# Paged attention's own keys: one float32 product replaced by three float32r products of high parts and rests

## The edit

The projection copies each unit of values out of PSUM twice, once plain (into `roped`) and once rounded to float32r; GpSimd subtracts, and both parts are stored. `load_own_values` loads both. VectorE makes the spread probabilities in two parts as well: the rounded blocks by one operation of 512 columns, the rests by four of 32 rows and 128 columns. TensorE makes three float32r products in place of one float32 product. The spread blocks keep one buffer for each part, so that `spread_own` waits for the group before.

```diff
-        m.v_dram = scratch("v_dram", [2, B, HALF, S, D])
+        m.v_dram = scratch("v_dram", [2, B, 2 * HALF, S, D])
...
-        m.vg = gathered.enter_context(nc.sbuf_tensor("gathered_values", [P, 2, KT * HALF * D + D], F32, side="right"))
+        m.vg = gathered.enter_context(nc.sbuf_tensor("gathered_values", [P, 2, KT * HALF * D], F32, side="right"))
+        m.own_v = gathered.enter_context(nc.sbuf_tensor("own_values", [P, 2, 2, D], F32, side="right"))
...
 def load_own_values(pool, m, n, half):
-    pool.dma_start(own_value_block(m, half),
-                   m.v_dram[half, bass.ds(n, 1), :, :, :].rearrange("o h s d -> (o h s) d")).then_inc(m.v_in[half], 16)
+    pool.dma_start(exact(m.own_v[:, half, :, :]),
+                   exact(m.v_dram[half, bass.ds(n, 1), :, :, :].rearrange("o (a h) s d -> (o h s) a d", a=2))).then_inc(m.v_in[half], 16)
...
-                sp.wait_ge(released, u + 1 + LEAD)
+                sp.wait_ge(v_split, u + 1)
                 for b in range(BPT):
                     sp.dma_start(m.v_dram[u // TILES, (u % TILES) * BPT + b, :, :, :].rearrange("h s d -> s h d"),
-                                 stage_v[b * S:(b + 1) * S, u % RING, :].rearrange("s (h d) -> s h d", h=HALF)).then_inc(v_out[u % RING], 16)
+                                 stage_v[b * S:(b + 1) * S, u % RING, :, :].rearrange("s a (h d) -> s (a h) d", h=HALF)).then_inc(v_out[u % RING], 16)
...
+            for u in range(VU):
+                pool.wait_ge(released, u + 1 + LEAD)
+                nc.gpsimd.tensor_tensor(exact(stage_v[:, u % RING, 1, :]), roped[:, u % RING, :], stage_v[:, u % RING, 0, :],
+                                        ALU.subtract).then_inc(v_split, 1)
+            pool.wait_ge(v_split, VU)
...
-                nc.scalar.activation(stage_v[:, u % RING, :], bank(m, u % RING), ACT.Copy).then_inc(released, 1)
+                nc.scalar.activation(roped[:, u % RING, :], bank(m, u % RING), ACT.Copy)
+                nc.scalar.activation(exact(stage_v[:, u % RING, 0, :]), bank(m, u % RING), ACT.Copy).then_inc(released, 1)
...
             def output_own(g, i):
                 pe.wait_ge(own_spread, g + 1 + LEAD)
-                nc.tensor.matmul(out_bank(i), own_value_block(m, i % 2), own_t[:, i % 2, :], start=False, stop=True,
-                                 skip_group_check=True).then_inc(group_summed, 1)
+                for v, p in ((0, 0), (0, 1), (1, 0)):
+                    ins = nc.tensor.matmul(out_bank(i), exact(m.own_v[:, i % 2, v, :]), exact(own_t[:, p, :]), start=False, stop=(v == 1),
+                                           skip_group_check=True)
+                ins.then_inc(group_summed, 1)
...
+            link(nc.vector.memset(own_t[:, 1, :], 0.0))
...
             def spread_own(g, i):
                 dve.wait_ge(own_turned, g + 1 + LEAD)
-                dve.wait_ge(group_summed, g + 1 - 2 + LEAD)
-                nc.vector.tensor_tensor(own_t[:, i % 2, :].rearrange("p (h n) -> p h n", h=HALF),
+                dve.wait_ge(group_summed, g + LEAD)
+                apart(dve, m)
+                nc.vector.tensor_tensor(exact(own_t[:, 0, :].rearrange("p (h n) -> p h n", h=HALF)),
                                         own_bank().unsqueeze(1).broadcast_to([P, HALF, P]),
-                                        own_rows.unsqueeze(2).broadcast_to([P, HALF, P]), ALU.mult).then_inc(own_spread, 1)
+                                        own_rows.unsqueeze(2).broadcast_to([P, HALF, P]), ALU.mult).then_inc(own_high, 1)
+                dve.wait_ge(own_high, g + 1 + LEAD)
+                for h in range(HALF):
+                    rows, cols = slice(h * S, (h + 1) * S), slice(h * P, (h + 1) * P)
+                    ins = nc.vector.tensor_tensor(exact(own_t[rows, 1, cols]), own_bank()[rows, :], own_t[rows, 0, cols], ALU.subtract)
+                ins.then_inc(own_spread, 1)
```

More of the change, by code:

```diff
@@ L239, in value_block @@
     return m.vg[:, half, k * HALF * D:(k + 1) * HALF * D]
-def own_value_block(m, half):
-    return m.vg[:, half, KT * HALF * D:KT * HALF * D + D]
 def gather_block(pool, t, m, half, k):
@@ L295, in project_all @@
     raw, roped = region("raw", [RING, 512]), region("roped", [RING, 512])
-    stage_q, stage_v = region("stage_q", [RING, 512]), region("stage_v", [RING, 512])
+    stage_q, stage_v = region("stage_q", [RING, 512]), region("stage_v", [RING, 2, 512])
     prod_s, junk = region("prod_s", [2, 512]), region("junk", [512])
@@ L324, in project_all @@
     staged = sem("staged")
+    v_split = sem("v_split")
     m.q_out = q_out = [sem(f"q_out{i}") for i in range(RING)]
@@ L693, in attend_pages @@
     own_turned = sem("own_turned")
-    own_spread = sem("own_spread")
+    own_high, own_spread = sem("own_high"), sem("own_spread")
     group_summed = sem("group_summed")
@@ L825, in _ @@
         def _(dve):
-            for s in (maxed, biased, inverted, normed, own_spread):
+            for s in (maxed, biased, inverted, normed, own_high, own_spread):
                 dve.sem_inc(s, LEAD)
```

## The program it belongs to

```python
q = rope(rmsnorm(x @ Wq.T)); k = rope(rmsnorm(x @ Wk.T)); v = x @ Wv.T
k_all = jnp.concatenate([k_cache[block_table], k], axis=1)
v_all = jnp.concatenate([v_cache[block_table], v], axis=1)
scores = jnp.einsum('bqhd,bkhd->bhqk', q, k_all) * SCALE
scores = jnp.where(valid[:, None, None, :], scores, -1e+30)
probs = jax.nn.softmax(scores, axis=-1)
o = jnp.einsum('bhqk,bkhd->bqhd', probs, v_all)
cond = jnp.einsum('bse,de->bsd', o.reshape(bsz, seqlen, HQ * D), Wo)
...
```

## Where the time went without the edit

| | us |
|---|---|
| time, median of 3 runs | 1448.34 (1448.17 to 1449.66) |
| profiled execution, its own time | 1449.27 |
| its span in the trace | 1447.5 |
| TensorE matmuls busy | 1368.3 (95%) |
| TensorE weight loads busy | 1116.3 (77%) |
| VectorE busy | 955.1 (66%) |
| ScalarE busy | 819.8 (57%) |
| GpSimd busy | 754.5 (52%) |
| own keys' product (L798), 128 passes | 0.594 each, 337.4 to 993.1 |

### One profiled run, no edit

One profiled execution on the slowest core, in us unless ns is written; L12 is line 12 of the kernel. 1 busy time (PEld: TensorE's weight loads), 2 busy tenths in 40 slices (PEclk: granted clock), 3 DMA queues, 4 the chain that ended last, 5 costly groups with the idle time before them and its releaser, 6 DMA issues. The chain is left out here.

```text
span 1447.5 us, 30485 instructions
## 1 busy us (share of the span) xinstructions
PE 1368.3 (95%) x8272; PEld 1116.3 (77%) x8272; DVE 955.1 (66%) x2588; ACT 819.8 (57%) x2122; POOL 754.5 (52%) x970
## 2 busy tenths in 40 slices
PE   7999999989999999999999999998989988999698
PEld 6878888868888888888878788887868865666496
DVE  4678878857666766676766676676960027888427
ACT  4689999866556655665655566655322325445312
POOL 1277777884555555555555565654756631212022
PEclk9999999989999999999999999999999999999899
DMA  7543434356787788888888888882111150000441
GB/s 225 146 146 109 138 112 116 123 149 198 229 249 226 239 241 246 236 246 234 244 232 234 241 236 246 237 245 63 45 44 44 51 196 3 0 0 0 131 153 58
DMA packets 246425, 228.39 MB, mean 158 GB/s; under 512 B 29200, under 2 KB 209584, under 8 KB 244592
## 3 DMA queue, kind: packets, MB, share of 16 engines
q1 hardware_dynamic: 216080, 134.70, 32.0%
q0 software_dynamic: 30304, 93.20, 21.4%
HBM read 200.44 MB, written 27.34 MB: 157 GB/s over the span
## 5 line engine op out<-in xcount | busy, mean ns | idle before, releaser
L249 POOL DMA_INDIRECT gathered_values<-in_v,idx_now x256 | 260.7, 1018 | 115.2 <-issue 60.2
L860 DVE CUSTOM_DVE_ANT_0 wk<-psum,wk 128x544 f32<-128x544 f32 x256 | 185.4, 724 | 187.9 <-PE psum L772 180.6
L891 ACT ACTIVATE wk<-psum 128x512 f32<-128x512 f32 x256 | 152.9, 597 | 242.8 <-PE psum L778 241.6
L792 PE MATMUL psum<-wk,gathered_values 128*128 128x128 f32 x2048 | 271.2, 275 | 3.5 <-DMA gathered_values<-v_dram 2.3
L792 PEld LDWEIGHTS psum<-wk,gathered_values 128*128 128x128 f32 x2048 | 248.8, 192 | 5.2 <-DMA gathered_values<-v_dram 3.4
L414 POOL TENSOR_SCALAR roped<-raw,wk 128x128 f32<-128x128 f32 x320 | 192.3, 618 | 96.7 <-DVE raw L596 96.4
L885 ACT ACTIVATE wk<-wk,small 128x544 f32<-128x544 f32 x256 | 191.7, 749 | 28.3 <-DVE small L864 4.1
L771 PE MATMUL psum<-gathered_keys,qb 128*128 128x288 f32 x512 | 172.0, 418 | 17.2 <-DMA gathered_keys<-in_kT 12.4
L628 PE MATMUL psum<-w_high,x_high 128*128 128x512 f32 x384 | 157.7, 411 | 9.1 <-DVE w_low L537 9.1
L778 PE MATMUL psum<-ident,wk 128*128 128x128 f32 x1024 | 154.3, 273 | 0.6 <-DVE wk L840 0.6
L772 PE MATMUL psum<-gathered_keys,qb 128*128 128x256 f32 x512 | 153.2, 381 | 0.0
(11 more groups left out here) (253 smaller groups left out, 2558.4 us busy)
## 6 DMA issues: line engine op xcount, KB each, us to landing
gathered_keys<-in_kT SPq DMA_DIRECT2D x1024, 64.0 KB
q_dram<-stage_q SPq DMA_DIRECT2D x64, 256.0 KB, 2.3
qb<-q_dram POOLq DMA_DIRECT2D x64, 256.0 KB
gathered_values<-in_w SPq DMA_DIRECT2D x11, 1024.0 KB, 5.7
wo_raw<-in_wo SPq DMA_DIRECT2D x32, 256.0 KB, 2.7
big<-lag_dram SPq DMA_DIRECT2D x32, 256.0 KB, 5.2
v_dram<-stage_v SPq DMA_DIRECT2D x64, 64.0 KB, 1.8
k_dram<-stage_q SPq DMA_DIRECT2D x16, 256.0 KB, 2.5
```

What stands on the lines that cost most here:

```text
L249: pool.indirect_dma_start(out=value_block(m, half, k), out_offset=None, in_=t["v"].rearrange("a g k n -> (a g k) n"), in_offset=bass.Indir ...
L792: ins = nc.tensor.matmul(out_bank(j // HALF)[:, r * P:(r + 1) * P], value_block(m, slot, k)[:, r * D:(r + 1) * D], probs_t[:, j % 2, k * P ...
L860: nc.vector.tensor_tensor_reduce(out=masked[:, j % 2, :], in0=scores_bank(j), in1=mask[:, j // HK, :], scale=1.0, scalar=-3.0e38, op0=ALU. ...
L891: nc.scalar.activation(probs_t[:, j % 2, :], turned_bank(), ACT.Copy).then_inc(p_copied, 1)
```

## A guess before measuring

The prediction took TensorE to set the pace in the attention over pages. It summed 1448 + 5 (attention) + 1 (projection) = 1454 us and forecast 1453.5 us, 8 times in 10 between 1438 and 1468.

## On the chip

The kernel now needs 1.7% more time.

| | before | after |
|---|---|---|
| time, median of 6 runs each | 1449.0 us | 1472.7 us (1470.51 to 1479.12) |
| ratio, 95% interval | | 1.0166 [1.0148, 1.0184] |
| span of the profiled execution | 1447.5 us | 1471.1 us |
| weight load of the first own product starts | 337.3 us | 347.0 us |
| ... of the last one | 992.7 us | 1017.0 us |

The account below looks back on a forecast made before the run.

Parts of the forecast that it names:

- The product's gain: Attention, TensorE: three float32r passes take 0.68 us instead of 0.86, saving 0.18 us 64 times, 11.5 us.
- VectorE's chain: Attention: subtractions and wait take 0.9 us against 0.67 slack; transposes wait 0.23 us; 64 groups end about 5 us later.
- The larger load: Attention: second half of own values, 64 KB a group, beside a DMA busy eight tenths of the time, costs nothing.
- The projection: 16 units: second ScalarE copy (0.6 us each), GpSimd subtraction, twice the bytes stored; ScalarE has some idle time, so 1 us.
- The way to the other side: Attention: subtractions overlap under 0.6 us or transposes mostly have more room; 11.5 us come whole, 1437 us; faster 0.3.

## Afterwards

### Why the prediction missed

The forecast was 1453.5 us with a range up to 1468; the change took 1472.7 us for 1449.0, so it is slower, as said, by four to five times as much. The main cause of the measured outcome is the four subtractions that VectorE now makes ahead of each own product, which waits for the last of them in every group. Without them the attention took 654.8 us for 670.0, and the ratio to the kernel before fell from 1.0166 to 1.0095: 10 to 15 us. The rest comes from the new projection (with everything else old, a ratio of 1.0054, some 8 us) and the larger load of own values (5 us by itself, up to 10 beside the new projection). The faster product gives back about 10 us.

**The product's gain, forecast 11.5 us: nearly right.** Three float32r passes were to take 0.18 us a group less than the float32 product. From the start of the last pass over cached values to the first scores behind the own product 0.97 us pass in the kernel before, and 0.81 with three float32r products and no subtractions: 0.16 a group, 10 us in all. The attention as a whole shows 8.6 us (663.4 to 654.8), and the ratios 0.25%, which is within their intervals.

**VectorE's chain, forecast at 16.5 us: near in size by luck, as the wait stands elsewhere.** The prediction put the subtractions and a wait at 0.9 us a group. The spread would then end at 713.18, just before the own product loads at 713.22, so that only the transposes behind it waited, 0.23 us a group; the whole gain of 11.5 would be lost and 5 us more. (Its own terms, 0.23 less 0.18, give 3 us.) Measured, the work behind the spread takes 1.2 us: the subtractions start 0.30 us apart, where 0.2 was estimated from an operation of 32 columns on SBUF, and these have 128 columns and read PSUM. So the own product itself waits, a step that the prediction did not have: the stretch of 0.81 us becomes 1.17 in the mean, 0.36 a group and some 23 us in all, and the transposes add 1 to 2. TensorE made some of it good, which the prediction ruled out: with the subtractions it waited 12.2 us for keys ahead of the scores, without them 18.2. What is left is 15.2 us by the traces and 10 by the ratios. With 1.2 in place of 0.9 the prediction's own sum would have given some 19 us more on top. The Trainium skill, "VectorE: DVE Perf Modes", section on the TRN2 errata, gives a fixed cost for each instruction, 120 cycles and one per element from PSUM at 0.96 GHz; an estimate by it is 0.26 us for such a subtraction, nearer to the 0.30 seen than 0.2 was.

**The larger load, forecast at nothing: a step that failed in the attention.** The prediction read a DMA busy in eight tenths of the time as one with room. But TensorE already waited at the start of many half batches for keys (12.4 us in all), and this is where an average says least: all loads of a half batch must land within its 10.4 us. With nothing changed but the bytes of this load the kernel took 0.32% more, 1452.5 us for 1446.8. With the new projection and the old attention it took 1454.7 us without the load's second half and 1466.4 with it, ratios to before of 1.0054 and 1.0120. In the changed kernel the waits for keys are no longer than before (12.2 us for 13.9), since the subtractions cover them; the load was not taken out of that kernel, so its price there is not known. The change also cuts the load into 512-byte packets: the software queue moves 45,664 packets for 30,304. How much of the cost is that is not settled: laying the parts side by side left the attention at 658.5 us, within the scatter, and did not make the kernel faster.

**The projection, forecast at 1 us: the other step that failed.** The prediction counted busy time of ScalarE and did not follow the chain through the staging buffers. It runs from ScalarE's copy over GpSimd's subtraction, SyncE's stores and their landing back to ScalarE, which must have one of four buffers free, and which also splits the weights that TensorE needs next. GpSimd joined that chain with a queue of its own ahead of it: it waits for the last tile of x, then issues nine table loads, and is free at 19.55 us where the first values were staged at 13.9. TensorE stood idle for 6.14 us ahead of its second chunk, for 1.34 before. With the new projection and everything else old, load included, the kernel took 1454.7 us for 1446.8 and its first own product started 8.0 us later. When GpSimd asked for its tables earlier and subtracted from 14.1 us on, TensorE's idle stretch shrank to 3.52 us and the attention started 5.2 us earlier. Nearly all that was left of the stretch beyond 1.34 us was VectorE: its four subtractions for the next weights began no later than before and took 4.54 us for 2.50, two of them beside GpSimd's new ones. The prediction had no term for that. What the doubled stores cost was not tried alone.

**The way to the other side** was that the subtractions overlap to under 0.6 us, or that the transposes have more room in most groups than in the one read. The subtractions take 1.19 us, and the room is the same 0.85 us in all 63 groups of the kernel before that the trace shows. Even with none of the subtractions the kernel was slower than before (ratio 1.0095): the steps left out were the load and the projection.

By the traces the sum is: projection +8.0, load +10.6, product -8.6, subtractions +15.2, in that order of edits, which makes 25 us where the changed kernel shows 24.3; by the measured ratios of the same kernels +0.54%, +0.66%, -0.25% and +0.71%. Each trace is one execution, and the attention of like code and load differed by up to 5.2 us from one to another. Counted from the 655.4 us of the kernel before, the load is 8.0 and not 10.6; by the three kernels with subtractions and the whole load (664.8, 665.6 and 670.0 us), these cost 10.0 to 15.2.

### What to carry to other kernels

An engine's busy share says little about room: follow each new piece of work to the buffer or semaphore that it delays, and ask what its engine has queued ahead of it. Check every consumer behind the longer chain, the nearest first: here it was the product itself and not the transposes behind it. Where the busiest engine waits at the start of each batch for loads, 3% more bytes cost 0.3% of the time, however moderate the DMA's mean share. Splitting one operation into small ones multiplies its fixed time: four of 128 columns took 1.19 us here where one of 512 took 0.67. Price them from a row with the same kind of source and the same number of columns.

### What the runs showed of the hardware

**A VectorE subtraction took 5.20 us beside GpSimd's, for 0.69 alone.** The eight subtractions that make x's rests took 691 to 694 ns before. In the changed kernel, beside four GpSimd subtractions that ran back to back from 19.55 to 24.59 us, one of VectorE's took 5.20:

```profile
19.95 5.20 DVE L536 TENSOR_TENSOR x_low<-gathered_keys,x_high 128x512 fp32r<-128x512 f32 x1 [2.03 <-ACT x_high L456]
```

It ended 0.56 us after the last of the four. Where GpSimd's subtractions were spread out, with the tables asked for earlier, the same operation took 1.37 to 1.88 us beside one of them. The slowed subtractions of the weights end likewise, 0.54 to 0.56 us after the GpSimd subtraction beside them. The Trainium skill, "SBUF — State Buffer", section "Who interferes with whom", says that a VectorE instruction with two SBUF inputs contends with a GpSimd instruction that reads SBUF, and that the shared port pair is an exclusive lock. The trace agrees, and shows that VectorE did not get in between the four.

**An idle stretch of 6.14 us was followed by half the clock.** In the 4.7 us behind it the granted clock was 0.50, 1.2 GHz of the levels 1.2 and 2.4, and passes of 512 columns started 0.43 us apart; at 44 us the clock was 1.00 again. Behind the 3.52 us of the kernel with early tables it was 0.64 on the mean of 4.8 us. The gap so cost more than its own length: some 11 passes at 0.2 us extra, 2 us.
